# State scans of a Mamba block: the second block's scan in two places by turns, a partial sum for each batch, and GpSimd's gate work ahead of the scans

**Profiler page.** The page is one execution under the profiler, slowest core; times in us unless marked ns, Lnnn a source line. Parts: engine busy times, 40 slices in busy tenths (PEclk is TensorE's granted clock), DMA queues, the critical chain, the costliest instruction groups (busy, mean ns, idle before and its releaser), DMA issues. The chain is left out here.

```text
span 1199.1 us, 21270 instructions
## 1 busy us (share of the span) xinstructions
PE 1070.0 (89%) x7811; PEld 663.4 (55%) x7811; DVE 998.1 (83%) x1333; ACT 818.5 (68%) x1623; POOL 571.6 (48%) x457
## 2 busy tenths in 40 slices
PE   6899999999998869899999989989998995489993
PEld 4222222222223244578887865478887884288892
DVE  5999989999994677789999975879998998567774
ACT  3289888999997537867777825887777741455561
POOL 5401340101011120069999980049999994455663
PEclk9689999999999888899999998899999996699996
DMA  5210101000001400112222200112222214611124
GB/s 153 64 41 15 29 15 28 16 28 16 15 2 39 121 18 3 55 46 96 89 71 90 88 36 3 55 36 89 86 83 80 88 54 183 98 35 41 41 48 119
DMA packets 44532, 69.29 MB, mean 58 GB/s; under 512 B 12453, under 2 KB 25893, under 8 KB 44430
## 3 DMA queue, kind: packets, MB, share of 16 engines
q1 hardware_dynamic: 38694, 60.61, 16.4%
q0 software_dynamic: 2496, 5.14, 1.7%
q10 hardware_dynamic: 3240, 2.20, 0.6%
HBM read 55.45 MB, written 9.13 MB: 54 GB/s over the span
## 5 line engine op out<-in xcount | busy, mean ns | idle before, releaser
L2129 PEld LDWEIGHTS m_pair<-filter_w,delta_x_t 128*128 128x128 f32 x2560 | 293.7, 192 | 50.1 <-issue 50.1
L2129 PE MATMUL m_pair<-filter_w,delta_x_t 128*128 128x112 f32 (+3 forms) x2560 | 299.9, 277 | 21.4 <-DVE h_t L2139 17.7
L531 DVE TENSOR_REDUCE neg_max<-max_ps 128x1 f32<-128x1024 f32 x256 | 296.0, 1215 | 18.8 <-PE max_ps L520 18.7
L647 ACT ACTIVATE exp_scores<-score_k 128x512 f32<-128x512 f32 x512 | 270.9, 606 | 30.3 <-PE score_k L639 24.5
L2162 POOL TENSOR_TENSOR normed<-h_t,c_row 128x1024 f32<-128x1024 f32 x64 | 153.0, 2390 | 134.6 <-DVE h_t L2139 130.7
L2108 ACT ACTIVATE decay<-delta,a_log 128x1024 f32<-128x1024 f32 x128 | 145.7, 1141 | 88.2 <-DVE h_t L2139 86.4
L520 PE MATMUL max_ps<-k_rows,q_rows 48*128 48x512 bf16 x512 | 165.5, 406 | 12.1 <-DVE neg_max L531 9.7
L2100 ACT ACTIVATE filter_w<-filter,b_t 128x112 f32<-128x112 f32 (+1 forms) x576 | 167.4, 374 | 0.0
L639 PE MATMUL score_k<-q_rows,k_rows 51*128 51x512 bf16 x512 | 164.1, 392 | 2.4 <-ACT exp_scores L647 0.6
L2139 DVE TENSOR_TENSOR_SCAN h_t<-decay,m_pair 128x1024 f32<-128x1024 f32 x64 | 146.0, 2281 | 20.4 <-POOL normed L2162 15.0
L666 PE MATMUL av_ps<-exp_scores,v_cols 128*32 128x256 f32 x2048 | 158.9, 395 | 0.0
(11 more groups left out here) (309 smaller groups left out, 1416.8 us busy)
## 6 DMA issues: line engine op xcount, KB each, us to landing
c_row<-c_rows SPq DMA_DIRECT2D x64, 512.0 KB, 3.7
gate_up_all<-in_gate_up_w SPq DMA_DIRECT2D x8, 512.0 KB, 7.0
qk_parts<-part SPq DMA_DIRECT2D x12, 256.0 KB, 2.9
delta<-h_t SPq DMA_DIRECT2D x24, 128.0 KB, 2.3
q_rows<-qk_parts SPq DMA_DIRECT2D x91, 32.0 KB
down_all<-in_down_w SPq DMA_DIRECT2D x8, 256.0 KB, 7.3
moe_normed<-normed SPq DMA_DIRECT2D x4, 512.0 KB, 13.0
k_rows<-qk_parts SPq DMA_DIRECT2D x15, 96.0 KB
```

What stands on the lines that cost most here:

```text
L531: ve.tensor_reduce(nm[leg % 2][:, 4 * j + qt:4 * j + qt + 1], mps[:, bank:bank + 2, :].rearrange("p a q -> p (a q)"), AX_X, ALU.max, negat ...
L647: ac.activation(pt[a % 4][:, HEADS[r % 4], :], eps[:, bank, :], ACT.Exp, scale=SC).then_inc(*exped.up())
L2129: mm = pe.matmul(vps[blk][:, lo:hi], self.duT[b][:, c, blk * P:(blk + 1) * P], wf[g % 3][:, lo:hi], start=True, stop=True)
```

**Timings so far.**

| | before |
|---|---|
| median of 3 runs | 1210.42 us (1209.42 to 1211.23) |
| the profiled execution, its own time | 1200.42 us, span 1199.1 us |
| PE busy | 1070.0 us (89%) |
| DVE busy | 998.1 us (83%) |
| ACT busy | 818.5 us (68%) |
| POOL busy | 571.6 us (48%) |
| mean granted clock of TensorE | 0.934 |

**Computes.**

```
dA = exp(delta[..., None] * -exp(a_log))          # 2 batches x 1024 tokens x 256 channels x 16 states
mi = delta[..., None] * Bm[:, :, None, :] * xb[..., None]
def scan_fn(carry, inp):                          # along the tokens
    v = 0.6 * v + mi_t
    h = dA_t * h + v
    y_t = einsum('ben,bn->be', h, C_t)            # a sum over the 16 states
y = ys + dp * xb                                  # the skip term
y = y * silu(z)
return einsum('ble,de->bld', y, ow)
# around it, for each of the two inner layers: x = x + block(rmsnorm(x))
# and around both:  x = x + gate_row * (the Mamba output)
```

**Change tried.** The block-1 scan is written to two places by turns (`hh[g % 2]`), so the scan of a step waits for GpSimd's product of two steps back and not of the last. `yacc` has a place for each batch. The three places `yp` go round through both batches without a break, so that the PSUM sum of batch 0 is closed and gated in step 1 of batch 1. GpSimd makes the skip terms of both batches, and in inner layer 1 all ten gate operations, before its first product instead of between products.

```diff
-        self.hh, self.yacc = (self.HT[:, k * S:(k + 1) * S] for k in range(2))
-        self.yp = [self.du[:, k // 2, k % 2, :] for k in range(3)]
-        self.yp_last = self.N[:].rearrange("p a d -> p (a d)")[:, S:]
+        places = [self.du[:, k // 2, k % 2, :] for k in range(4)]
+        normed = self.N[:].rearrange("p a d -> p (a d)")
+        self.yp, self.yp_last = places[:3], normed[:, S:]
+        self.hh = [normed[:, 0:S], self.HT[:, 0:S]]
+        self.yacc = [self.HT[:, S:2 * S], places[3]]
...
# the end of mamba_inputs
-        po.wait_ge(*self.conv_last.at())
+        for m in (self.conv_last.at(), self.du_v.at()):
+            po.wait_ge(*m)
+        po_skip(0)
+        for m in bands[1][1:]:
+            po.wait_ge(*m)
+        po_skip(1)
+        if l == NL - 1:
+            self.po_gate_inputs()
...
+    def po_gate_inputs(self):
+        po, step = self.po, self.mod_g
+        po.wait_ge(*self.outs_done)
+        for b in range(NB):
+            row = self.mrow[1][:, b, 2:3, :].to_broadcast([P, NBLK, D])
+            wait_from(po, *step.at())
+            po.tensor_tensor(self.ow[:, :, b, :], self.ow[:, :, NL - 1, :], row, ALU.mult).then_inc(*step.up())
+        po.wait_ge(*self.normed.at())
+        for c in range(NC):
+            ts, row = slice(4 * c, 4 * c + 4), self.mrow[1][:, c // 2, 2:3, :].to_broadcast([P, 4, D])
+            po.wait_ge(*step.at())
+            po.tensor_tensor(self.xm[:, ts, :], self.xm[:, ts, :], row, ALU.mult).then_inc(*step.up())
+            po.wait_ge(*step.at())
+            po.tensor_tensor(self.X[:, ts, :], self.X[:, ts, :], self.xm[:, ts, :], ALU.add).then_inc(*step.up())
+        self.inputs_gated = step.at()
...
# po_skip
-            wait_from(po, gated.sem, NBLK * (NB * l + b))
-            po.tensor_scalar(yacc, xb[:, 1, b, :], self.dp[:, l, 1:2], None, ALU.mult).then_inc(*skip.up())
+            wait_from(po, gated.sem, NBLK * (NB * (l - 1) + b + 1))
+            po.tensor_scalar(yacc[b], xb[:, 1, b, :], self.dp[:, l, 1:2], None, ALU.mult).then_inc(*skip.up())
...
# ve_scan
-            wait_from(ve, (ys, yg)[blk].sem, g)
-            ve.tensor_tensor_scan((hps[:], hh)[blk], da[u % 4], vps[blk][:], 0.0, ALU.mult, ALU.add).then_inc(*hs.up())
+            wait_from(ve, (ys, yg)[blk].sem, g - blk)
+            ve.tensor_tensor_scan((hps[:], hh[g % 2])[blk], da[u % 4], vps[blk][:], 0.0, ALU.mult, ALU.add).then_inc(*hs.up())
+        def kind(b, n):
+            return (b * DS + n) % 3
...
# ve_output: yp[n % 3] becomes yp[kind(b, n)], and so its wait
...
# po_output
-            po.tensor_tensor(yp_last, hh, csb[g % 3][:], ALU.mult).then_inc(*yg.up())
-            if n == 0:
-                po_skip(b)
+            po.tensor_tensor(yp_last, hh[g % 2], csb[g % 3][:], ALU.mult).then_inc(*yg.up())
             po.wait_ge(yg.sem, g + 1)
-            po.wait_ge(*skip.at())
-            po.tensor_tensor(yacc, yacc, yp_last, ALU.add).then_inc(*added.up())
+            po.tensor_tensor(yacc[b], yacc[b], yp_last, ALU.add).then_inc(*added.up())
...
# pe_sums
-            if n % 3 == 0 and n:
+            k = kind(b, n)
+            if (b, n) == (0, 0) or b and n == 1:
+                pe_skip(b)
+            if k == 0 and (b or n):
                 pe_sum(1, pair.at(), False)
-            if n % 3 == 1:
-                pe_sum(0, (ys.sem, state(b, n - 1) + 1), False)
-            if n == DS - 1:
-                pe_sum(0, (ys.sem, state(b, n) + 1), True)
+            if k == 1:
+                pe_sum(0, (ys.sem, state(b, n)), b > 0 and n == 0)
+            if (b, n) == states[-1]:
+                pe_sum(k, (ys.sem, state(b, n) + 1), True)
...
# the loop over the 32 states
             ve_scan(b, n, 0)
-            if b and n == 0:
+            if b and n == 1:
                 ve_gate(b - 1, 0)
...
-            if b and n == 0:
+            if b and n == 1:
                 first_done = ve_gate(b - 1, 1)
-            if n % 3 == 2:
+            if kind(b, n) == 2:
                 po_pair(b, n)
             po_output(b, n)
-            if l == NL - 1 and n % 3 == 0 and g and gates < NB + 2 * NC:
-                po_gate_inputs(gates)
-                gates += 1
-                self.inputs_gated = self.mod_g.at()
-            if n == 0:
-                pe_skip(b)
             pe_sums(b, n)
...
+        for engine in (ac, ve):
+            engine.wait_ge(yg.sem, state(*states[-1]))
```

More of the change, by code:

```diff
@@ L1490, in ve_rms_norm, with mamba_inputs @@
             self.rms_normed[t] = self.normed.at()
-    def mamba_inputs(self, l, in_w, y_ready, ac_filter, ac_decay, pe_momentum):
+    def mamba_inputs(self, l, in_w, y_ready, ac_filter, ac_decay, pe_momentum, po_skip):
         pe, ve, ac, po, sp = self.pe, self.ve, self.ac, self.po, self.sp
@@ L2137, in ve_scan @@
             ve.wait_ge(decay.sem, u + 1)
-            wait_from(ve, (ys, yg)[blk].sem, g)
-            ve.tensor_tensor_scan((hps[:], hh)[blk], da[u % 4], vps[blk][:], 0.0, ALU.mult, ALU.add).then_inc(*hs.up())
+            wait_from(ve, (ys, yg)[blk].sem, g - blk)
+            ve.tensor_tensor_scan((hps[:], hh[g % 2])[blk], da[u % 4], vps[blk][:], 0.0, ALU.mult, ALU.add).then_inc(*hs.up())
+        def kind(b, n):
+            return (b * DS + n) % 3
         def ve_output(b, n):
-            g = state(b, n)
+            g, k = state(b, n), kind(b, n)
             ve.wait_ge(c_in[g % 3].sem, 16 * (g // 3 + 1))
             ve.wait_ge(hs.sem, NBLK * g + 1)
-            if n % 3 in yp_read:
-                ve.wait_ge(*yp_read[n % 3])
-            ve.tensor_tensor(yp[n % 3], hps[:], csb[g % 3][:], ALU.mult).then_inc(*ys.up())
+            if k in yp_read:
+                ve.wait_ge(*yp_read[k])
+            ve.tensor_tensor(yp[k], hps[:], csb[g % 3][:], ALU.mult).then_inc(*ys.up())
         def po_pair(b, n):
@@ L2161, in po_output @@
             wait_from(po, added.sem, g)
-            po.tensor_tensor(yp_last, hh, csb[g % 3][:], ALU.mult).then_inc(*yg.up())
-            if n == 0:
-                po_skip(b)
+            po.tensor_tensor(yp_last, hh[g % 2], csb[g % 3][:], ALU.mult).then_inc(*yg.up())
             po.wait_ge(yg.sem, g + 1)
-            po.wait_ge(*skip.at())
-            po.tensor_tensor(yacc, yacc, yp_last, ALU.add).then_inc(*added.up())
-        def pe_sum(kind, ready, last):
+            po.tensor_tensor(yacc[b], yacc[b], yp_last, ALU.add).then_inc(*added.up())
@@ L2171, in pe_sum @@
+        def pe_sum(k, ready, last):
             pe.wait_ge(*ready)
             for c in range(2):
-                mm = pe.matmul(yps[:, c * CH:(c + 1) * CH], self.ident[:], yp[kind][:, c * CH:(c + 1) * CH],
+                mm = pe.matmul(yps[:, c * CH:(c + 1) * CH], self.ident[:], yp[k][:, c * CH:(c + 1) * CH],
                                start=False, stop=last, skip_group_check=True)
             mm.then_inc(*ysum.up())
-            yp_read[kind] = ysum.at()
+            yp_read[k] = ysum.at()
@@ L2187, in ve_gate @@
+            if (b, n) == states[-1]:
+                pe_sum(k, (ys.sem, state(b, n) + 1), True)
         def ve_gate(b, blk):
-            ve.wait_ge(*(ysum, added)[blk].at())
-            y = (yps[:], yacc)[blk]
+            ve.wait_ge(*(ysum.at(), (added.sem, state(b, DS - 1) + 1))[blk])
+            y = (yps[:], yacc[b])[blk]
             ve.tensor_tensor(zs[:, blk, b, :], zs[:, blk, b, :], y, ALU.mult).then_inc(*gated.up())
             return gated.at()
[L2193 to L2209, removed]
@@ L2211, in mamba_scan @@
         states = [(b, n) for b in range(NB) for n in range(DS)]
-        first_done, gates = None, 0
-        self.mamba_inputs(l, in_w, y_ready, ac_filter, ac_decay, pe_momentum)
+        first_done = None
+        self.mamba_inputs(l, in_w, y_ready, ac_filter, ac_decay, pe_momentum, po_skip)
         for g in range(3):
```

**Forecast.** VectorE paces the scans, with GpSimd binding inner layer 1. Removing 15.0 + 3.8 = 18.8 us of waits gives 1191.6 us; a third of 6 us returned to TensorE makes 1193.5 us, range 1189 to 1200.

**Effect.** Run time went down by 1.5%.

The changed kernel takes 1190.87 us (median of 6 executions, 1187.67 to 1197.01) against 1209.92 us for the kernel before in the same series; the ratio is 0.985, with a 95% interval of 0.9818 to 0.9881. Timed once more beside another series of the kernel before it took 1187.55 us, ratio 0.9839 (0.9792 to 0.9885). The profiled executions have spans of 1199.1 us before and 1186.4 us after, only 12.7 us apart; why that is less is the last point of the part on why.

A forecast was written before the change was run, and what follows sets the result against it.

The forecast's parts named there:

- The main cause: VectorE's scans: waits for GpSimd to read the block-1 scan's single place, 15.0 us, and 3.8 us for the decay, go.
- The waits as the sum of the gain: VectorE's waits in the scans: nearly all of 15.0 + 3.8 = 18.8 us lies on the path and goes, giving 1191.6 us.
- the next limit: TensorE in the scans: three steps take 17.4 us at most; 6 us come back over 21 triples, a third taken.
- The gate operations: GpSimd in inner layer 1: 18.1 us per three steps with one, over VectorE's 17.07 us; moving them out leaves 16.9 us.
- Their price at the start: Inner layer 1's start: ten gate operations, some 11 us, may delay GpSimd's first products about 3 us, covered by the second place.
- After the scans nothing changes: Behind the scans: nothing changes, as GpSimd's last product and addition stay; no gain or loss counted.
- The fall of the clock as the way to be slower: Scans: TensorE's granted clock falls from 1.00 to 0.93, about 15 us more, 1225 us; chance of slower 0.03.

**Why the time fell as predicted, and which terms of the sum were off.**

**The outcome and its cause.** The kernel went from 1209.9 to 1190.9 us, where 1193.5 us had been predicted, with a range of 1189 to 1200. The main cause is the one named: VectorE's block-1 scan had a single place to write to and stood still until GpSimd had read it, 15.0 us in 20 waits, and 3.8 us for a decay that came late one step behind such a wait. In the changed kernel both are gone, and the two stretches of scans take 188.6 and 187.9 us for 194.6 and 197.9 us: 15.9 us. With the place alone made single again the kernel took 1201.7 us, and the wait of 0.51 us stood in the trace once in three steps. With the place alone doubled in the kernel before it took 1200.2 us, and no scan waited for GpSimd. The parts of the change overlap and do not add up: the second place alone shortened the scans by 11.3 us, all the rest of the change without it by 8.3 us, both together by 15.9 us.

That the total came so near has some luck in it. The sum gave the scans 16.9 us, and they gave 15.9 us. Another 3.6 us came from the input stage between them, which the prediction left out; without them the time would have been some 1194.5 us, still inside the range.

**The waits as the sum of the gain.** The prediction took all 15.0 + 3.8 = 18.8 us of waits as gained, less a loss to TensorE. The waits did go, and the scans gave 15.9 us, 2.9 us less. VectorE's idle time within the two stretches, small gaps included, fell from 26.8 to 9.0 us, by 17.8 us, but its busy time rose by 1.9 us. This rise had no term in the prediction: at the change of batch VectorE's gating of block 1 now meets GpSimd's work and takes 1.79 us in inner layer 0 and 2.42 us in inner layer 1, where it took 1.20 us both times before.

The other loss is to the next limit, which the prediction named, TensorE. It allowed 2 us for it, a third of 0.3 us in each of 21 groups of three steps. Measured were 17.30 us for three steps in the changed kernel and 17.08 us with half of TensorE's sums left out, which is VectorE's own pace, so 0.22 us in each of some 16 undisturbed groups, 3.5 us against that pace: the mechanism was right, the size too small by 1.5 us. Not all of the 3.5 us is missing from the 18.8 us of waits, as a group with a wait of 0.51 us took 17.69 us before, 0.61 us over 17.08 us. How much faster sums could give back is another matter: the kernel without half of them had its two stretches shorter by only 1.4 us.

**The gate operations.** The prediction held that inner layer 1 was bound by GpSimd, 18.1 us for three steps with a gate operation against VectorE's 17.07 us, and so that the operations had to leave for the scans to run at VectorE's pace. In the kernel before it was so bound: three steps there took some 18.0 us. But as a reason to move the operations this step failed. With two places and the ten operations back between the products, that stretch of scans took 187.8 us, as without them: a debt of 0.8 us in each of ten groups, of which the longer step at the change of batch gave 2.7 us back, fitted into the lag that the second place allows. GpSimd's products started up to 5.1 us after their scan's end, and the nearest scan still had 2.0 us to spare. The debt was paid behind the scans, where the output product waited 3.26 us for the last gate operation: 81.1 us up to the first expert tile instead of 74.5 us. Moving them is worth about 6.6 us, but at the end of the queue and not in the scans. An engine that is too slow for the pace costs nothing until somebody waits for its last result.

**Their price at the start.** The ten operations were put at 11 us, and the first product at 3 us later. They ran for 12.4 us, the product began 3.1 us after its scan's end, and VectorE did not wait. The mechanism held, and the size was 1.4 us short.

**The sum's place for each batch and the later gating.** The prediction gave them no price. With only the second place added to the kernel before, the pass from batch 0 to batch 1 in inner layer 1 took 3.8 us longer than in the changed kernel, since the gating of batch 0 had to wait 1.41 us for GpSimd's sum and 1.13 us for TensorE's, and the skip term of 2.84 us stood in GpSimd's queue there. These parts have not been run one by one.

**"After the scans nothing changes".** From the last scan's end to the first expert tile it is 74.58 us before and 74.52 us after, so this held. But the prediction left out the input stage between the two stretches of scans, in which 3.6 us were gained: 77.2 us for 80.8 us. VectorE's and TensorE's work in it is the same (VectorE is busy for 55.3 and 55.4 us); the granted clock of TensorE is not. It has two levels, 1.00 (2.4 GHz) and 0.50 (1.2 GHz), and the table gives its mean over the stage and the time at the lower one. In all eight profiles the length goes with it:

| kernel | clock in the stage | at the lower level, us | stage, us |
|---|---|---|---|
| before, profiled again | 0.84 | 27.3 | 84.5 |
| before | 0.87 | 20.5 | 80.8 |
| changed, half of the sums left out | 0.87 | 20.5 | 80.8 |
| before with the second place alone | 0.89 | 17.1 | 79.9 |
| changed, with one place | 0.91 | 13.7 | 78.5 |
| changed (twice), and with the gate operations back | 0.96 | 6.8 | 77.2 |

In the kernel before the stage's first output products take 3.81 us for 32 matmuls, at the higher level. The second 32, behind an idle time of 3.34 us, take 6.53 us, and the granted clock is 0.50 during most of them; in the changed kernel they take 5.44 us behind the same idle time. The Trainium skill, in "TensorE: Matmul & The Clock Gate", section "What's actually happening", says that the clock is low by default and released by how busy the array has lately been; the fall behind an idle time agrees. Why the changed kernel and the one with the gate operations back fall into the better pattern each time is not settled, and so it is not shown that the 3.6 us belong to the change. TensorE's idle time in the scans before the stage does not explain it alone: it fell from 9.0 us to 5.0 us in these two, but it was 4.5 us in the kernel before with the second place, where the clock was 0.89.

**The fall of the clock as the way to be slower.** The prediction's strongest case against itself was a lower clock in the scans, for 1225 us. The granted clock there is 0.98 to 1.00 as before. It did not come about.

**Why the two profiles are only 12.7 us apart.** The profiled executions have spans of 1199.1 us before and 1186.4 us after, where the medians are 19 us apart. At the first expert tile the changed kernel is 20.45 us ahead, at the last 13.0 us. The kernel before, profiled again, took 124.8 us for its expert tiles and not 115.0 us, and the two profiles of the changed kernel and the four of variants of either kernel took 122.5 to 125.5 us. So the first profile of the kernel before was the short one there, by 7.5 to 10.5 us; its own time was 1200.4 us where the median is 1209.9 us. What stops the expert tiles for 0.3 to 2.9 us at a time stays open; the profile puts part of ScalarE's idle time there down to "issue", time in which the engine waited for nothing that the profile shows.

**What to carry to other kernels.**

When one engine waits a little for another at every step, first ask whether the two are locked together by a single buffer. A second place lets the slower queue lag by about a step, and its load within the loop stops mattering as long as the lag that it gathers over the loop stays below that. Then look where the queue ends: whatever reads its last result pays the lag, so side work goes to the time in which that engine idles anyway. And take the next engine's load for the same steps from the trace before adding up the waits, since part of them will come back under its name.

**What the runs showed of the hardware.**

VectorE's gating of block 1, whose two inputs both lie in SBUF, and GpSimd's work stretch each other when they meet. VectorE and GpSimd at the change of batch in the changed kernel, and its gating of batch 1 later, with no large operation of GpSimd beside it:

```profile
883.11 2.36 POOL L2185 TENSOR_TENSOR delta_x<-delta_x 128x1024 f32<-128x1024 f32 x1
...
884.12 2.42 DVE L2223 TENSOR_TENSOR silu_z<-silu_z,h_t 128x1024 f32<-128x1024 f32 x1
...
885.42 3.33 POOL L2194 TENSOR_TENSOR normed<-h_t,c_row 128x1024 f32<-128x1024 f32 x1
...
977.00 1.22 DVE L2223 TENSOR_TENSOR silu_z<-silu_z,delta_x 128x1024 f32<-128x1024 f32 x1
```

The gating takes 2.42 us where it takes 1.22 us undisturbed, and GpSimd's product 3.33 instead of 2.36 us. The times fit turns: VectorE's operation ends 1.1 us after GpSimd's addition ends (885.47), and GpSimd's next one 2.2 us after VectorE's end (886.54). The Trainium skill, in "SBUF — State Buffer", section "Who interferes with whom", says that a VectorE instruction with two SBUF inputs contends with a GpSimd instruction that reads SBUF, and that the second to come is blocked until the first has ended; the trace agrees, with 1.2 us on one side and 1.0 us on the other. In the kernel before VectorE came first, and only GpSimd's product, behind it, was longer:

```profile
893.90 1.20 DVE L2190 TENSOR_TENSOR silu_z<-silu_z,h_t 128x1024 f32<-128x1024 f32 x1
...
894.12 3.20 POOL L2162 TENSOR_TENSOR normed<-h_t,c_row 128x1024 f32<-128x1024 f32 x1 [0.54 <-DVE h_t L2139]
```

The scans and products of the loop read one input from PSUM, and they keep their 2.27 and 1.22 us beside a GpSimd that is busy nearly all the time.
